# Attention and feed-forward on eight cores: all tiles of the probabilities transposed by DMA, and projection weights loaded in fourths

## The chip, the cores and the metric

The kernel runs on one Trainium2 chip, on eight cores that share nothing but the weights in HBM. Each core computes 1024 of the 8192 tokens (two sequences of 4096). The metric is the device time of the slowest core in microseconds; less is better.

## The reference

`x` is [2, 4096, 2048]. Every token's output is `x + attention(xn) * silu(ffn(xn))`, where `xn` is the layer-normalized token.

```python
q, k, v = xn @ Wq, xn @ Wk, xn @ Wv           # 16 heads of 128
scores = q k^T, masked to 0 <= diff < 2048    # a causal window of 2048 tokens
attn = softmax(scores / sqrt(128))
s = (attn v) @ Wo
xq = activation_quant(rms_norm(xn))           # whole numbers up to 127, with a scale
g = silu(xq @ sign(W_g).T); u = xq @ sign(W_u).T
out = x + s * silu((g * u) @ sign(W_d).T)
```

## The kernel before, in words

A core holds 3072 tokens (24 tiles of 128): its own 1024 and the 2048 ahead of them, which its attention window needs. Every engine has its own list of instructions, in a fixed order, and waits on semaphores. The stages follow each other: normalization with the first projections (to about 290 us), projections with attention (to about 1155 us), gate and up products with the rest of the attention (to about 1510 us), output projection, the remaining gate and up products, and the down projection.

**Weights of the projections.** Wq, Wk and Wv are each cut into four quarters `g` of 512 columns (four heads). A quarter is 4 MB in HBM and 2 MB in SBUF, as the load casts to bf16. `load_quarter` (L1277) brings one with one DMA on the POOL queue. The quarters take turns in two places, WA and WB (`QUARTER`, L89); `FREED` (L93) says how many groups of 16 products (`s_pg`) must be done before the old quarter in a place is no longer used. `project` (L369) waits for the count of `s_w[base]`. In each later quarter the order is K (24 groups), Q (8), V (24).

**Attention.** For each of 16 heads and 8 query tiles there is a block `j` (128 in all) of 128 queries and 2176 keys (17 tiles). Its steps are:

- PE: `scores` (L404), five products into the PSUM tensor `sc`, once the exponential of block j-1 has read that tensor.
- DVE: `maximum` (L743), with the mask; ACT: `exponentials` (L1034) from PSUM into one of two buffers P; DVE: `probabilities` (L734), which divides by the sum (`s_nrm`).
- Transposes of P (queries x keys) to keys x queries: tiles 0 to 7 by a DMA transpose that ACT issues (`transposed_by_dma`, L1052, `s_dt`); tiles 8 to 15 and tile 16 by PE (`transpose_p`, L456) into the PSUM bank `pav`, read from there by ACT or DVE (`evict_part`, L1044 and L756). There are four buffers for the result and two for P, so exponential j waits for both kinds of transposes of j-2.
- PE: `values` (L463) for two blocks at once, into `pav`; DVE: `context` (L764).

**The order of the work** is written out in two lists that every engine walks. `beside_projections` (L133) puts 28 products of the projections to each of 96 blocks: scores after 4 products of a block's stretch, PE's transposes of the block before at +10 and +18, the DMA transpose at +27, and the values of a pair at +23 in every second stretch. `beside_gate` (L158) puts 16 gate and 16 up products to each of the 32 blocks left. There ACT also runs Silu and takes the signs of weights, and as exponential and Silu are in different tables it loads a table for each.

On the ACT queue a DMA transpose is issued in order with ACT's other work: what follows in ACT's list waits until the issue has gone out. On the POOL queue stand, in order, the loads of quarters, of keys and values of the heads (`load_keys`, `load_values`, from HBM, where the projections' results were spilled) and of gate, up and down weights (`load_weights`, 512 KB each). SP stores the spilled keys, queries and values, and the contexts.

Of the kernel before, what the change touches and what calls it, by code (L numbers as in the profile page):

```python
# [9 lines left out]
BF16 = mybir.dt.bfloat16  # L10
# [117 lines left out]
DT = 8  # L128
PARTS = [(8, 16), (16, 17)]
NPART = len(PARTS)  # L130


def beside_projections():  # L133
# [4 lines left out]
    for j in range(96):  # L138
        at[4 + 28 * j] = ("s", j)
        if j < 95:  # L140
            at[4 + 28 * j + 27] = ("d", j)
            for part in range(NPART):
                at[4 + 28 * (j + 1) + 18 - 8 * (NPART - 1 - part)] = ("t", j, part)
# [14 lines left out]
def beside_gate():  # L158
# [3 lines left out]
    for n in range(2 * OP):  # L162
# [62 lines left out]
def build_program():  # L225
# [23 lines left out]
    with contextlib.ExitStack() as stk:  # L249
# [17 lines left out]
        PT = PAV[:].bitcast(BF16)  # L267
# [69 lines left out]
        s_t = sem("s_t")  # L337
        s_pt = sem("s_pt")
# [29 lines left out]
        def _(e):  # L368
            def project(u, k0, k1, m=0):  # L369
# [5 lines left out]
                if k0 == 0:  # L375
                    if (kind, g) == ("k", 0):
                        e.wait_ge(s_wk0[sub], 16)
                    elif (kind, g) == ("q", 0):
                        e.wait_ge(s_w[base], 64)
                    else:  # L380

                        e.wait_ge(s_w[base], 16 * (n if base == WA else n + 1))
# [65 lines left out]
            def bank_free(j, part):  # L448


                if j % 2 == 1 and part == 0 and j >= 3:
                    e.wait_ge(s_cx, (j - 1) // 2)
                elif NPART * j + part > 0:
                    e.wait_ge(s_pt, NPART * j + part)

            def transpose_p(j, part):  # L456
                r0, r1 = PARTS[part]
                if part == 0:
                    e.wait_ge(s_nrm, j + 1)
                bank_free(j, part)  # L460
                transpose_block(PT, p_col(j % 2) + r0 * 128, r1 - r0).then_inc(s_t, 1)
# [129 lines left out]
            for step in beside_projections():  # L591
# [4 lines left out]
                elif step[0] == "t":  # L596
                    transpose_p(*step[1:])
                elif step[0] == "av":
                    values(step[1])
            for step in beside_gate():  # L600
# [6 lines left out]
                elif step[0] == "t":  # L607
                    transpose_p(*step[1:])
# [38 lines left out]
        def _(e):  # L647
# [108 lines left out]
            def evict_part(j, part):  # L756
                r0, r1 = PARTS[part]
                c0 = pt_col(j % 4)
                if part == 0 and j >= 4:
                    e.wait_ge(s_av, j // 2 - 1)  # L760
                e.wait_ge(s_t, NPART * j + part + 1)
                e.tensor_copy(AR[:, c0 + r0 * 128:c0 + r1 * 128], PT[:, 0:(r1 - r0) * 128]).then_inc(s_pt, 1)

# [8 lines left out]
            for step in beside_projections():  # L772
# [88 lines left out]
            for n in range(2 * OP):  # L861
# [9 lines left out]
                if n <= 32:  # L871
                    evict_part(j - 1, 0)
                scaled_gate(n)
                if n <= 32 and NPART == 2:
                    evict_part(j - 1, 1)
# [60 lines left out]
        def _(e):  # L936
# [97 lines left out]
            def exponentials(j):  # L1034
# [3 lines left out]
                if j >= 2:  # L1038
                    e.wait_ge(s_t, NPART * (j - 1))
# [4 lines left out]
            def evict_part(j, part):  # L1044
                r0, r1 = PARTS[part]
                c0 = pt_col(j % 4)
                if part == 0 and j >= 4:
                    e.wait_ge(s_av, j // 2 - 1)
                e.wait_ge(s_t, NPART * j + part + 1)
                e.copy(AR[:, c0 + r0 * 128:c0 + r1 * 128], PT[:, 0:(r1 - r0) * 128]).then_inc(s_pt, 1)  # L1050

# [459 lines left out]
```

## Time and profile before

| | |
|---|---|
| median of 3 runs | 2611.97 us |
| runs | 2611.97, 2599.63, 2863.33 us |
| the profiled execution | 2604.0 us, span of its slowest core 2602.2 us |
| spans of the eight cores | 2575.4 to 2602.2 us |
| granted TensorE clock, mean | 0.985 to 0.991 |
| PE busy / DVE / ACT / POOL | 96% / 48% / 42% / 14% of the span |
| DMA queues, share of 16 engines' span | POOL 34.7%, SP 12.0%, ACT 11.7% |
| DMA transposes | 128, median 4.2 us from issue to landing |
| loads of a quarter, to landing | 2048 KB each: Wv 16.1, Wk 13.2, Wq 19.7 us |
| loads of gate, up, down weights, to landing | 512 KB each: 5.9, 7.3, 6.6 us |

The profile is of one execution, on the slowest core. PE is TensorE's matmul, PEld its weight load, DVE VectorE, ACT ScalarE, POOL GpSimd; ACTq and SPq are the DMA issues on these engines. A time in a row counts from the start of the span. A bracket behind a row tells how long the engine had been idle and what released it.

### The profile page before, as it was taken

The page shows a single profiled execution, that of the slowest core. Times are in us where ns is not written, and L with a number is a line of the kernel's source. Part 1 is how long each engine was busy: PE and PEld are TensorE (multiplying, and loading weights), DVE is VectorE, ACT ScalarE, POOL GpSimd, SP SyncE. Part 2 cuts the span into 40 slices and gives each one's busy share as a digit, 9 for nine tenths or more (in the row PEclk, how much of TensorE's full clock was granted, in tenths as well). Part 3 has the DMA queues.
Part 4 walks back from the last instruction along what each step waited for, and adds up shares of the span by engine and source line. Part 5 has one row for each costly group of instructions (what it writes and reads, how often), then busy time and mean ns, then how long its engine had stood idle before and what let it go on. Part 6 is the DMA issues. An engine that isn't in the chain of part 4 may idle for free.

```text
span 2602.2 us, 37293 instructions; the slowest of 8 cores (2575.4 to 2602.2 us)
## 1 busy us (share of the span) xinstructions
PE 2492.4 (96%) x13185; PEld 1236.8 (48%) x13344; DVE 1259.6 (48%) x2081; ACT 1105.0 (42%) x1032; POOL 371.8 (14%) x454
## 2 busy tenths in 40 slices
PE   6987899999999899999999999999999999999999
PEld 3544354554545455555555444444444444444444
DVE  3464265665656466556666323667667660101011
ACT  4665232333333233357777401544545443333231
POOL 0000000000000000000000000554554551000000
PEclk9998999999999999999999999999999999999999
DMA  8732745535474646746555668556666568767471
GB/s 219 211 122 81 187 90 104 118 70 134 108 127 80 122 94 123 168 126 106 114 114 92 131 128 160 100 89 106 107 114 111 103 116 216 179 143 168 82 172 48
DMA packets 249973, 323.91 MB, mean 124 GB/s; under 512 B 146112, under 2 KB 187584, under 8 KB 245312
## 3 DMA queue, kind: packets, MB, share of 16 engines
q0 software_dynamic: 38432, 163.60, 34.7%
q1 hardware_dynamic: 72736, 99.18, 12.0%
q10 hardware_dynamic: 138624, 58.74, 11.7%
q8 instruction: 112, 1.84, 0.3%
q14 instruction: 69, 0.57, 0.1%
HBM read 358.68 MB, written 63.44 MB: 162 GB/s over the span
## 4 chain that ended last, share of the span: by engine, by line
PE 82%; DMA 5%; DVE 4%; ACT 3%; issue 3%; ACTq 1%; DVEq 0%
PE sc L557 13%; PE sc L624 11%; PE pa L398 10%; PE pa L394 9%; PE pa L557 5%; PE pa L624 4%; DMA AR<-AR 4%; PE pav L473 4%; PE sc L421 4%; PE sc L398 3%; PE pa L494 3%; PE sc L394 3%; PE sc L533 3%; PE pav L557 3%; PE pa L511 3%
## 5 line engine op out<-in xcount | busy, mean ns | idle before, releaser
L1066 ACT ACTIVATE AR<-AR 128x2048 f16<-128x2048 bf16 (+1 forms) x192 | 360.0, 1907 | 286.5 <-DMA AR<-wd 196.2
L398 PE MATMUL pa<-AR 128*128 128x512 bf16 x1536 | 365.0, 385 | 0.1
L557 PE MATMUL sc<-AR 128*128 128x512 f16 x1552 | 341.3, 379 | 0.0
L749 DVE CUSTOM_DVE_ANT_0 sc<-sc,MASK 128x1920 f32<-128x1920 f32 x128 | 277.0, 2164 | 111.4 <-PE sc L421 108.3
L1050 ACT COPY AR<-pav 128x1024 bf16<-128x1024 bf16 x95 | 96.1, 1012 | 518.8 <-PE pav L428 468.5
L624 PE MATMUL sc<-AR 128*128 128x512 bf16 x1254 | 284.7, 379 | 1.4
L1041 ACT ACTIVATE AR<-sc,smx 128x2176 bf16<-128x2176 f32 x128 | 265.9, 2077 | 37.1 <-DMA AR<-AR 30.8
L394 PE MATMUL pa<-AR 128*128 128x512 bf16 x1122 | 264.9, 381 | 1.4
L557 PEld LDWEIGHTS sc<-AR 128*128 128x128 f16 x1552 | 151.9, 98 | 183.0
L398 PEld LDWEIGHTS pa<-AR 128*128 128x128 bf16 x1536 | 144.1, 99 | 153.2 <-issue 7.9
L930 DVE TENSOR_TENSOR AR<-AR,SIL 128x512 f32<-128x512 f32 x32 | 22.0, 688 | 396.7 <-ACT SIL L1142 396.7
L624 PEld LDWEIGHTS sc<-AR 128*128 128x128 bf16 x1280 | 125.2, 98 | 151.0
L394 PEld LDWEIGHTS pa<-AR 128*128 128x128 bf16 x1152 | 107.1, 98 | 112.6 <-issue 1.6
L494 PE MATMUL pa<-AR 128*128 128x512 f16 x640 | 152.7, 379 | 0.1
L428 PE MATMUL pav<-IDN,AR 128*128 128x128 bf16 x1344 | 124.1, 223 | 26.3 <-ACT AR L1050 22.3
L511 PE MATMUL pa<-AR 128*128 128x512 f16 x640 | 148.1, 379 | 0.0
L421 PE MATMUL sc<-AR 128*128 128x512 bf16 (+1 forms) x582 | 130.2, 348 | 13.9 <-ACT AR L1041 10.7
L557 PE MATMUL pa<-AR 128*128 128x512 f16 x608 | 137.4, 379 | 0.0
L473 PE MATMUL pav<-AR 128*128 128x256 bf16 x1024 | 125.6, 277 | 9.7 <-DMA AR<-AR 9.7
L428 PEld LDWEIGHTS pav<-IDN,AR 128*128 128x128 bf16 x1344 | 95.0, 100 | 79.2 <-issue 36.2
L738 DVE RECIPROCAL smx<-smx 128x1 f32<-128x1 f32 x128 | 21.0, 164 | 208.5 <-ACT AR L1041 208.5
L624 PE MATMUL pa<-AR 128*128 128x512 bf16 x502 | 119.9, 379 | 0.5
(121 smaller groups left out, 2957.9 us busy)
## 6 DMA issues: line engine op xcount, KB each, us to landing
AR<-wg POOLq DMA_DIRECT2D x64, 512.0 KB, 5.9
AR<-wu POOLq DMA_DIRECT2D x64, 512.0 KB, 7.3
AR<-wd POOLq DMA_DIRECT2D x64, 512.0 KB, 6.6
AR<-x_tm ACTq DMA_DIRECT2D x16, 1024.0 KB, 8.0
d_v<-AR SPq DMA_DIRECT2D x24, 512.0 KB, 3.8
d_k<-AR SPq DMA_DIRECT2D x24, 512.0 KB, 5.5
AR<-d_k POOLq DMA_DIRECT2D x16, 768.0 KB, 7.4
AR<-d_v POOLq DMA_DIRECT2D x16, 768.0 KB, 8.5
```

The lines of the kernel that those rows point to most:

```text
L394: mm = e.matmul(bank, AR[:, x0:x0 + 128], AR[:, w0:w0 + 512], start=(k == 0), stop=(k == DC - 1))
L398: mm = e.matmul(bank, AR[:, w0:w0 + 128], tokens(0, b if kind == "k" else 4 + b, k), start=(k == 0), stop=(k == DC - 1))
L421: mm = e.matmul(SC[:, b * 512:b * 512 + n], AR[:, q0:q0 + 128], AR[:, c0:c0 + n], start=True, stop=True)
L428: tr = e.transpose(bank[:, r * 128:(r + 1) * 128], AR[:, c0 + r * 128:c0 + (r + 1) * 128], IDN[:])
L473: e.matmul(PAV[:, 0:256], AR[:, v0:v0 + 128], pt[:, r:r + 17:16, :], start=(r == 1), stop=False)
L494: mm = e.matmul(BANK[6], f16(w0, 128), tokens(0, qb, k).bitcast(F16), start=(k == 0), stop=(k == DC - 1))
L511: mm = e.matmul(BANK[7], f16(w0, 128), tokens(0, qb, k).bitcast(F16), start=(k == 0), stop=(k == DC - 1))
L557: mm = e.matmul(BANK[m % 8], f16(w0 + k * 128, 128), a[:, k], start=(k == 0), stop=(k == 7))
L624: mm = e.matmul(BANK[qt], AR[:, q0:q0 + 128], AR[:, w0 + i * 512:w0 + (i + 1) * 512], start=(c == 0 and i == 0), stop=(c == 15 and i == 3))
L749: chain(e.tensor_tensor_reduce(SC[:, 128:2048], SC[:, 128:2048], MASK[:, 128 * t + 128:128 * t + 2048], -SCALE, 3e38, ALU.add, ALU.min, sm ...
L1041: e.activation(AR[:, p0:p0 + KEYS], SC[:, 0:KEYS], AF.Exp, bias=smx[:, c0 + 1:c0 + 2], scale=-1.0, accum_out=smx[:, c0 + 2:c0 + 3]).then_i ...
L1066: e.sign(out, AR[:, w0:w0 + 2048]).then_inc(s_sign, 1)
```

## The change

- PE transposes nothing of P any more: `transpose_p`, `evict_part` on ACT and DVE, their semaphores and their places in both lists go. In their place at +18 stands only the step `n`, at which DVE computes the probabilities. `values` no longer waits for the copies, and waits for the context copy of the pair before, which had used the same bank.
- The DMA transpose of a block takes all 17 tiles (2176 columns) instead of 8.
- A quarter comes as four parts of 512 KB (`load_fourth`), with four times the semaphore count. Beside the projections a part waits for `FREED` plus a number of groups: 0, 4, 8, 12 for Wq and Wk, and 0, 1, 3, 5 for Wv. Keys and values loads stand between the parts, and in two of three rounds the values of the group's last head move ahead of the next Wk quarter.

```diff
-DT = 8
-PARTS = [(8, 16), (16, 17)]
-NPART = len(PARTS)
...
         if j < 95:
             at[4 + 28 * j + 27] = ("d", j)
-            for part in range(NPART):
-                at[4 + 28 * (j + 1) + 18 - 8 * (NPART - 1 - part)] = ("t", j, part)
+            at[4 + 28 * (j + 1) + 18] = ("n", j + 1)
...
-        steps.append(("g", n, 8, 16))
-        if n <= 32:
-            for part, (k0, k1) in enumerate([(0, 12), (12, 16)][2 - NPART:]):
-                steps += [("t", j - 1, part), ("u", n, 0 if part == 0 else k0, k1)]
-        else:
-            steps.append(("u", n, 0, 16))
+        steps += [("g", n, 8, 16), ("u", n, 0, 16)]
...
             def values(p):
                 h, t0 = p // 4, 2 * (p % 4)
-                e.wait_ge(s_pt, NPART * min(2 * p + 3, 128))
                 for j in (2 * p, 2 * p + 1):
                     e.wait_ge(s_dt[j % 4], 16 * (j // 4 + 1))
+                if p > 0:
+                    e.wait_ge(s_cx, p)
...
-                elif step[0] == "t" and step[2] == NPART - 1:
-                    evict_part(*step[1:])
-
-                    probabilities(step[1] + 1)
+                elif step[0] == "n":
+                    probabilities(step[1])
...
-                e.dma_start_transpose(out=AR[:, c0:c0 + DT * 128].rearrange("p (r n) -> p r n", n=128),
-                                      in_=AR[:, p0:p0 + DT * 128]).then_inc(s_dt[j % 4], 16)
+                e.dma_start_transpose(out=AR[:, c0:c0 + KEYS].rearrange("p (r n) -> p r n", n=128),
+                                      in_=AR[:, p0:p0 + KEYS]).then_inc(s_dt[j % 4], 16)
...
-            def load_quarter(kind, g):
+            def load_fourth(kind, g, c, after=0):
+
                 base, n = QUARTER[kind, g]
                 if (kind, g) in FREED:
-                    e.wait_ge(s_pg, FREED[kind, g])
-                e.dma_start(out=AR[:, base:base + 8192],
-                            in_={"k": wk, "v": wv, "q": wq}[kind][g]).then_inc(s_w[base], 16)
+                    e.wait_ge(s_pg, FREED[kind, g] + after)
+                e.dma_start(out=AR[:, base + c * 2048:base + (c + 1) * 2048],
+                            in_={"k": wk, "v": wv, "q": wq}[kind][g, :, c * 2048:(c + 1) * 2048]
+                            ).then_inc(s_w[base], 16)
...
             e.wait_ge(s_x[0], 16)
-            load_quarter("v", 0)
+            for c in range(4):
+                load_fourth("v", 0, c)
...
                 load_values(a)
+                load_fourth("q", g, 0)
                 load_keys(a + 1)
-                load_quarter("q", g)
+                load_fourth("q", g, 1, 4)
...
                 load_values(a + 1)
+                load_fourth("q", g, 2, 8)
+                load_fourth("q", g, 3, 12)
                 load_keys(a + 2)
                 load_values(a + 2)
-                load_quarter("v", g)
+                load_fourth("v", g, 0)
+                load_fourth("v", g, 1, 1)
+                load_fourth("v", g, 2, 3)
                 load_keys(a + 3)
+                load_fourth("v", g, 3, 5)
                 if g < 3:
-                    load_quarter("k", g + 1)
+                    load_values(a + 3)
+                    load_fourth("k", g + 1, 0)
+                    load_fourth("k", g + 1, 1, 4)
+                    load_fourth("k", g + 1, 2, 8)
+                    load_keys(a + 4)
+                    load_fourth("k", g + 1, 3, 12)
                 else:
                     for n in range(4):
                         load_weights(n)
-                load_values(a + 3)
-                load_keys(a + 4)
+                    load_values(a + 3)
+                    load_keys(a + 4)
```

## Rows read from the trace of the kernel before

**Rows 1.** Busy us (count) by engine beside the projections, then clock, DMA share, GB/s.

```profile
290.00:1160.00 870.00, 823.42 (x4841) 439.44 (x4912) 502.89 (x892) 309.59 (x296) 29.60 (x55) 0.97 0.54 114
```

**Rows 2.** Chain of waits, one pair of blocks: start us, us, what.

```profile
502.44 0.92 PE sc L421 x5
...
505.51 0.45 PE pav L428 x8
...
507.69 0.06 PE pav L428
...
511.76 0.92 PE sc L421 x5
...
519.23 0.65 PE sc L421 x3
```

**Rows 3.** Timeline of the same pair, ACT and DVE: start us, us, engine, line, operation.

```profile
502.96 1.25 ACTq L1058 DMA_TRANSPOSE AR<-AR  x1
...
507.00 2.07 ACT L1041 ACTIVATE AR<-sc,smx 128x2176 bf16<-128x2176 f32 x1
...
510.45 1.25 ACTq L1058 DMA_TRANSPOSE AR<-AR  x1
...
515.61 0.14 DVE L752 DVE_READ_ACCUMULATOR2_ANT smx<- 128x1 f32 x1
```

**Rows 4.** Timeline, PE: scores of blocks 0, 89, 90 and 96.

```profile
290.88 1.08 PE L421 MATMUL sc<-AR 128*128 128x512 bf16 x5
...
1096.02 1.08 PE L421 MATMUL sc<-AR 128*128 128x512 bf16 x5
...
1110.32 1.08 PE L421 MATMUL sc<-AR 128*128 128x512 bf16 x4 [0.39 <-ACT AR L1041]
...
1154.08 1.08 PE L421 MATMUL sc<-AR 128*128 128x512 bf16 x5
```

**Rows 5.** Chain of waits, the longest pieces, one of seven.

```profile
416.29 22.48 DMA AR<-AR
```

**Rows 6.** Two transpose issues; landings of single ones issued at 1171.5, 1037.0, 1209.8, 1248.3.

```profile
307.17 10.86 ACTq L1058 DMA_TRANSPOSE AR<-AR  x1
...
1044.44 1.82 ACTq L1058 DMA_TRANSPOSE AR<-AR  x1
...
DMA to landing us min/median/max: 3.1/3.1/3.1
...
DMA to landing us min/median/max: 12.4/12.4/12.4
...
DMA to landing us min/median/max: 8.8/8.8/8.8
...
DMA to landing us min/median/max: 11.2/11.2/11.2
```

**Rows 7.** Timeline beside the gate products, ACT and DVE.

```profile
1190.96 1.50 ACTq L1058 DMA_TRANSPOSE AR<-AR  x1
...
1192.39 0.41 DVE L769 CAST AR<-pav 128x256 bf16<-128x256 f32 x1
1192.72 2.16 DVE L749 CUSTOM_DVE_ANT_0 sc<-sc,MASK 128x1920 f32<-128x1920 f32 x1
...
1195.82 1.28 ACT L1041 ACT_TABLE_LOAD   x1 [2.41 <-DVE smx L752]
...
1202.00 2.16 DVE L749 CUSTOM_DVE_ANT_0 sc<-sc,MASK 128x1920 f32<-128x1920 f32 x1
...
1211.61 2.16 DVE L749 CUSTOM_DVE_ANT_0 sc<-sc,MASK 128x1920 f32<-128x1920 f32 x1
```

**Rows 8.** Timeline of the kernel's start.

```profile
29.22 0.59 PE L394 MATMUL sc<-AR 128*128 128x512 bf16 x1 [1.26 <-DMA AR<-wv]
...
31.74 1.88 DVE L664 BATCH_NORM_STATS2 bn<-AR 128x6 f32<-128x512 f32 x3 [8.98 <-DMA AR<-x_tm]
```

**Rows 9.** DMA issues of a quarter of Wq: count, KB each, median us to landing.

```profile
AR<-wq POOLq DMA_DIRECT2D x3, 2048.0 KB, 19.7
```

More of the change, by code:

```diff
@@ L266, in build_program @@
         BANK = [SC[:, i * 512:(i + 1) * 512] for i in range(5)] + [PAV[:], PA[0][:], PA[1][:]]
-        PT = PAV[:].bitcast(BF16)
         XQT = SIL[:].bitcast(BF16)
@@ L336, in build_program @@
         s_nrm = sem("s_nrm")
-        s_t = sem("s_t")
-        s_pt = sem("s_pt")
         s_dt = [sem(f"s_dt{i}") for i in range(4)]
@@ L380, in project @@
                     else:
-                        e.wait_ge(s_w[base], 16 * (n if base == WA else n + 1))
+                        e.wait_ge(s_w[base], 64 * (n if base == WA else n + 1))
                     if 4 <= m and u < UNIT0:
@@ L446, in transpose_xq @@
                 tr.then_inc(s_tq, 1)
[L448 to L461, printed above, removed]
             def values(p):
                 h, t0 = p // 4, 2 * (p % 4)
-                e.wait_ge(s_pt, NPART * min(2 * p + 3, 128))
                 for j in (2 * p, 2 * p + 1):
                     e.wait_ge(s_dt[j % 4], 16 * (j // 4 + 1))
+                if p > 0:
+                    e.wait_ge(s_cx, p)
                 if p % 4 == 0:
@@ L595, in _ @@
                     scores(step[1])
-                elif step[0] == "t":
-                    transpose_p(*step[1:])
                 elif step[0] == "av":
@@ L606, in _ @@
                     scores(step[1])
-                elif step[0] == "t":
-                    transpose_p(*step[1:])
                 elif step[0] == "av":
@@ L754, in maximum @@
                                        smx[:, c0 + 1:c0 + 2]).then_inc(s_mx, 1)
[L756 to L762, printed above, removed]
             def context(p):
@@ L870, in _ @@
                     maximum(j)
-                if n <= 32:
-                    evict_part(j - 1, 0)
                 scaled_gate(n)
-                if n <= 32 and NPART == 2:
-                    evict_part(j - 1, 1)
             hidden_half(2 * OP - 1)
@@ L1038, in exponentials @@
                 if j >= 2:
-                    e.wait_ge(s_t, NPART * (j - 1))
                     e.wait_ge(s_dt[(j - 2) % 4], 16 * ((j - 2) // 4 + 1))
@@ L1042, in exponentials, with transposed @@
                              accum_out=smx[:, c0 + 2:c0 + 3]).then_inc(s_exp, 1)
[L1044 to L1050, printed above, removed]
-            def transposed_by_dma(j):
+            def transposed(j):
                 e.wait_ge(s_nrm, j + 1)
@@ L1080, in _ @@
                 elif step[0] == "d":
-                    transposed_by_dma(step[1])
-                elif step[0] == "t" and step[2] == 0:
-                    evict_part(*step[1:])
+                    transposed(step[1])
                     exponentials(step[1] + 1)
@@ L1090, in _ @@
                     if n <= 32:
-                        transposed_by_dma(95 + n)
+                        transposed(95 + n)
                     if n < 32:
@@ L1350, in _ @@
                             in_=wq[0, :, c * 2048:(c + 1) * 2048]).then_inc(s_w[WX], 16)
-            load_quarter("k", 1)
+            for c in range(4):
+                load_fourth("k", 1, c)
             e.wait_ge(s_xn, CT)
```

## The prediction

> **What bounds the kernel now.** I read the busy table by stage first, then the chain of waits, then the timeline of single stretches. TensorE (PE) is busy 823.4 of 870 us beside the projections [rows 1], where every block of scores, its softmax and its transposes run between projection products. There the chain is PE's own list of instructions, with no hole: two neighbouring blocks take 519.23 - 502.44 = 16.79 us, of which the nine transposes of a block take 0.45 + 0.06 = 0.51 us [rows 2]. So what is taken off PE there comes off the time. The stage is longer than that pattern, though: the scores of block 0 start at 290.88 and those of block 96 at 1154.08, 863.2 us, where 48 pairs of 16.79 make 805.9 [rows 4]. The missing 57.3 us are stalls. In the chain they are seven pieces of 10 to 25 us put down to the DMA transpose, its landing or its issue. One stands in [rows 5]: issued right behind a quarter of Wv, it took 22.48 us to land. The other transposes land 3.1 us after issue when nothing is beside them [rows 6]. Six of the seven follow a quarter of 2 MB; the seventh, at 1087 us, follows four blocks of gate weights, and that one costs 14.30 - 7.47 = 6.8 us [rows 4] (7.47 is the short interval of a pair). So 50.5 us of stalls hang on quarters.
>
> Beside the gate products it is another chain. From one maximum on DVE to the next, 1192.72 to 1202.00, every step waits for the one before: maximum, table load and exponential on ACT, table load and Silu, the gated product on DVE, next maximum [rows 7]. That is 9.28 us. The next interval is the same ring with the context copy (0.41) ahead of the maximum, 9.61 us [rows 7].
>
> **Part one, PE's transposes go.** 48 pairs x 1.02 = 49.0 us off PE beside the projections. Does something else bound the shorter interval? In the short one PE would need 7.47 - 0.51 = 6.96 us. The serial ring there is scores to end of maximum, 511.76 to 515.75, then 0.2 to start ACT, 2.08 for the exponential and some 0.3 back to PE [rows 2, 3]: 6.6 us. So PE still bounds it, by 0.3 us, and in the long interval by 2. The copies of the transposes (1.0 us of ACT, 0.2 of DVE per block) cost nothing now and go; if a copy now delays the exponential, that helps by 0.1 to 0.3. I take 49, bounds 42 and 52. Beside the gate PE's 33 x 0.51 us are not in the ring. The ring keeps its 18.89 per pair, so they give nothing there, or a few tenths where PE was late for it: 0 to 3 us, and I take 1.
>
> **Part two, the longer DMA transpose.** 17 tiles where 8 were. Alone, an issue takes ACT 1.25 us and lands at 3.1 [rows 3, 6]. The trace has none of 17. Below, only the issue grows (1.25 x 9/8 = 1.4 more): 4.5 us. Above, everything does: 6.6. The exponential that needs the buffer comes 13 us after the issue, and the values products about as late, so either is hidden. The issue itself would be 2.65 us, and ACT has 4.04 us until its next exponential in the long interval and 5.5 in the short one [rows 3]. Hidden, too.
>
> What isn't hidden is an issue that is held. With one 8-tile transpose waiting behind a load, the next issue was held 10.86 us, and ACT with it [rows 6]. So two of 8, 16 tiles, did not fit into what waits for the DMA engines. One of 17 then doesn't fit either, and each issue beside a load should hold ACT until the load is nearly through. Against this stands the issue at 1044.44, held only 0.57 us with another in front that had begun to move [rows 6]: the limit lies close to 16 tiles. I take it that 17 are held. The price, from rows: beside two weight loads an 8-tile transpose lands at 8.8 us, 5.7 later than alone, and beside two loads and one of keys or values at 11.2, 8.1 later [rows 6]. The issue would then end at about 1.25 + 5.7 = 7.0 and 9.3 us. In the gate stage ACT's next table load is due 1195.82 - 1190.96 = 4.9 us after the issue [rows 7]. So it is late by 2.1 or 4.4 us. PE, without its transposes and the wait for their copy, ends the up product some 0.7 us earlier against this ring, and the two loads start as much earlier: 1.4 and 3.7 us late. Of 16 such issues 12 are of the first kind and 4 of the second: 17 + 15 = 32 us lost; bounds 0 (nothing is held) and 12 x 2.4 + 4 x 5.5 = 51. Less the 1 us above: **+31 us in the gate stage**.
>
> Held issues beside the projections: a load of 512 KB takes 19.7 / 4 = 4.9 us at most [rows 9], so an issue right behind one ends by about 6 us. The long interval has 4.04 plus 2 us of PE's slack, the short one 5.5 plus 0.3: nearly nothing is lost. Where loads bunch it is more. Start of the stage (values, keys and one part at once): 1.5 us. Values, part, keys at 585 and 867: 2 together. The four gate weights at 1031, beside which a transpose landed at 12.4 but stalled nothing, as only a second issue would have been held [rows 6]: now exponential about 6.8 late, 2 of slack, 4.8. Token loads at 1078: 1.5. The weights at 1087: the 6.8 of now, and some 5 more, as the first issue is held already and the transpose behind it is twice as long. 0.9 us at the change to the gate stage as now, and 3 for what I haven't seen. Sum **25 us of stalls instead of 57.3: -32**; bounds 12 and 55.
>
> **Part three, quarters in four parts.** The POOL queue gets 30 more issues of about half a us each; it idles for hundreds. Behind a waiting part stand keys and values. Set against their needs, in groups of 16 products: keys of the third head of a group come behind the part at +12 groups (product 192 of the stage) and are needed at product 452. The tightest is the last part of Wv, released at +5 groups of the 8 after which it is needed, 48 products or 13 us ahead; a 512 KB load takes below 10. No stall, but only 3 us spare, three times.
>
> A rule speaks against the parts. The Trainium skill, "DMA: Bandwidth & Descriptors", Rules for kernel authors, wants at least 1 MiB per DMA for bandwidth, and the same page's fit under Anatomy of one DMA (2.0 us plus bytes at 436 GB/s) would make 12.8 us of four parts where one quarter is 6.8, an estimate. That would lengthen loads that nothing waits for, so it would change the sum only if the last part of Wv came late. This trace shows a quarter landing at 19.7 us, far from either.
>
> At the start of the kernel the Wv quarter is split, too. PE's first product waits for it (29.22) [rows 8]. Beside its large packets DVE waits 8.98 us for the next token load [rows 8]; with an even share of the engines I let that come 3 us sooner, and the quarter as much later. I take 3 us later for PE, kept to stage end; bounds -1 and 7.
>
> **Sum.** Profiled execution 2604.0 us (span 2602.2, slowest core): - 49 - 32 + 31 + 3 = 2557. The median of the runs is 2612, the lowest 2599.6, so this execution is in their middle, and I take 2557 for the median, too. That is 1.8 to 2.1% less.
>
> **Rivals.**
> 1. Forecast, chance 0.53: PE's 49 us come, the quarter stalls go, held issues give back 31 in the gate stage. 2535 to 2580.
> 2. Nothing is held, chance 0.25. For it: 0.57 us at 1044.44; against it: 10.86 and six like it. Then the gate stage gives 1 instead of taking 31, and the stalls fall to about 15: 2604 - 49 - 42 - 1 + 3 = 2515. The skill's "DMA: Bandwidth & Descriptors", Queues, rings and completion order, has each DMA engine alternate between queues by packets, by which a held issue would be let go after a few packets of the load and the time would be near this one. The landing of 8.8 us beside two loads, near their end, speaks against it.
> 3. Small packets starve behind parts as behind quarters, chance 0.15. The bytes are the same, and a transpose with twice the packets meets four loads instead of one. If each of the 32 parts beside the projections stalls 1.25 us on the mean, 40 of the 50 us come back: 2596.
> 4. Slower, chance 0.07. The 17-tile transpose costs more than in proportion, so that its issue takes D us each time. Beyond 4.9 it delays each of 33 gate intervals, beyond 5.8 each short one and beyond 6 each long one beside the projections, 48 of each. Losses pass the gains (81 - 3, counting the gate's 31 as part of them) at D = 6.2: 33 x 1.3 + 48 x 0.4 + 48 x 0.2 = 72. At D = 7 it is 69 + 58 + 48 = 175, and the time 2604 - 78 + 175 = 2701. Only an issue of 1.25 us for 8 tiles, linear so far, speaks against it.
>
> **Range and chances.** A measurement here tells about 2% (52 us) from no change, so faster by that is below 2552. 2510 to 2598 holds rivals 1 and 3 nearly whole and most of 2: 0.8. Faster by over 2%: 0.25 of the forecast's 0.53, and 0.24 of rival 2: 0.49. Within: 0.28 + 0.01 + 0.15 = 0.44. Slower: 0.07. Faster at all is all but rival 4.
>
> **What would show it.** PE: a pair of intervals of 15.8 us beside the projections; longer means the ring or an issue bounds it. ACT's transpose issue: 2.65 us alone, about 7 in the gate stage behind weight loads (2.65 everywhere: rival 2; over 5 everywhere: rival 4). Gate intervals: 9.3 and about 11 in turn. Stalls in the chain: none of 10 us behind a part of a quarter; the two behind gate weights remain, at 1031 new. First product near 32 us. The prediction fails if held issues cost ACT in each interval, or if the last part of Wv lands late (PE waiting for weights at the 8th group after a release).

## The result: slower, by 3.5%

The changed kernel takes 2706.99, 2890.15 and 2951.39 us in three runs, beside a median of 2611.97 before. In the last two, as in one run of the kernel before, one die had a lowered clock; such runs are left out of all ratios, so the comparison rests on 2706.99 and two more undisturbed runs of 2700.84 and 2680.83 us, and the ratio is **1.0347, 95% interval 1.021 to 1.0484**. The profiled execution took 2706.99 us where 2557 had been forecast and 2598 was the top of the range.

Of the profile after, here are the page's head, the share of the chain of waits by engine, the queue that carries the transposes, and the fastest and the slowest core:

```profile
span 2705.4 us, 34059 instructions; the slowest of 8 cores (2610.1 to 2705.4 us)
...
PE 2475.2 (91%) x12192; PEld 1180.2 (44%) x12192; DVE 1206.6 (45%) x1920; ACT 1017.7 (38%) x937; POOL 388.3 (14%) x484
...
PE 65%; DMA 9%; issue 8%; ACTq 7%; ACT 7%; DVE 5%; DVEq 0%; POOL 0%; POOLq 0%; SPq 0%
...
q10 hardware_dynamic: 286080, 96.49, 24.1%
...
core 6: 2610.1 us, clock 0.982
core 7: 2705.4 us, clock 0.964
```

PE did less and waited more, the share of the DMA engines that the ACT queue takes doubled (11.7% before), and the cores now differ by 95 us where they differed by 27. So a part of the loss is no fixed cost per block; it strikes some cores more often.

**Where the time went.** I cut each core's time at three exponentials on ACT: block 0, block 96 (the first beside the gate products) and block 127 (the last). On core 7 they start at 303.06, 1232.90 and 1557.18 us; on core 4 before, in the same way, at 296.8, 1158.5 and 1453.0.

| slowest core, us | before | after | difference | forecast |
|---|---|---|---|---|
| to the exponential of block 0 | 296.8 | 303.1 | +6 | +3 |
| beside the projections (0 to 96) | 861.7 | 929.8 | +68 | -81 |
| beside the gate (96 to 127) | 294.5 | 324.3 | +30 | +31 |
| the rest | 1149.2 | 1148.2 | -1 | 0 |

The sum is 103.2 us, the whole difference of the spans. The second row is what failed, by 149 us. On the mean of the eight cores that stage went from 852.9 to 872.6 us (835.7 to 929.8 by core), where the forecast makes 772.

PE's gain is there where nothing disturbs. Chain of waits on core 7, scores of three neighbouring blocks and a values product:

```profile
562.12 0.92 PE sc L407 x5
...
569.09 0.92 PE sc L407 x5
...
574.97 1.75 PE pav L445 x16
...
577.91 0.93 PE sc L407 x5
```

A pair is 577.91 - 562.12 = 15.79 us, 16.79 before [rows 2]. 48 such pairs would be 758 us; this I call the pattern, and what a stage takes beyond it, stalls. The stage is 172 longer than that on core 7, and 115 on the mean. These two rows are the shares of the chain by line, over the stage, first before (297 to 1158 us), then after (303 to 1233):

```profile
by line: PE pa L398 29.6%; PE pa L394 26.8%; DMA AR<-AR 12.3%; PE sc L421 9.0%; PE pav L473 8.8%; PE pav L428 4.9%; ACTq L1058 2.4%; ACT AR L1041 2.3%; issue 1.4%; ACT AR L1050 0.6%; DVE AR L740 0.6%; PE pa L494 0.4%; PE pav L478 0.3%; PE p
```

```profile
by line: DMA AR<-AR 18.1%; PE pa L384 16.8%; PE pa L380 16.7%; ACTq L1003 16.6%; ACT AR L994 8.1%; PE sc L407 7.0%; PE pav L445 6.0%; DVE sc L717 3.7%; issue 2.8%; DVE AR L708 1.9%; DVE smx L706 0.5%; DVE smx L720 0.3%; DVE sc L720 0.2%; PE
...
808.42 27.41 DMA AR<-AR
1122.21 37.28 DMA AR<-AR
```

The issue of the transpose on ACT went from 2.4% of 861 us (21 us) to 16.6% of 930 (154 us), a transposition's landing from 106 to 168 us, and the exponentials (L994) came onto the chain with them. Both kinds, in the timeline of ACT:

```profile
795.90 8.91 ACTq L1003 DMA_TRANSPOSE AR<-AR  x1
804.97 2.07 ACT L994 ACTIVATE AR<-sc,smx 128x2176 bf16<-128x2176 f32 x1 [10.36 <-issue]
...
808.42 17.14 ACTq L1003 DMA_TRANSPOSE AR<-AR  x1
825.90 2.08 ACT L994 ACTIVATE AR<-sc,smx 128x2176 bf16<-128x2176 f32 x1 [18.76 <-DMA AR<-AR]
```

First the exponential waits because ACT is still issuing. Then the issue itself takes 17 us, and the exponential after it waits for a transposition to land. The line L1003 over this stage (issue in ns, then landing), and four windows on core 7, the last three columns being the mean granted clock, the share of the DMA engines and GB/s:

```profile
L1003 ACTq DMA_TRANSPOSE AR<-AR x96: 2022/3170/24903, 308.1 to 1226.7; - x96
...
DMA to landing us min/median/max: 4.5/7.3/37.3
```

```profile
303.06:1232.90 929.84, 796.84 (x4021) 393.30 (x4020) 472.20 (x792) 218.67 (x198) 38.69 (x72) 0.93 0.88 136
...
560.00:576.00 16.00, 16.00 (x88) 8.25 (x86) 9.75 (x17) 4.33 (x4) 0.00 (x0) 1.00 0.47 100
...
795.00:835.00 40.00, 24.52 (x112) 11.20 (x110) 15.01 (x24) 4.33 (x4) 1.59 (x3) 0.83 1.30 94
...
808.00:814.00 6.00, 6.00 (x24) 2.49 (x23) 4.69 (x8) 0.00 (x0) 0.00 (x0) 0.78 1.27 15
```

A quiet pair moves 100 GB/s at 47% of the DMA engines. The 40 us around the collision at 808 move as much, 94 GB/s, at a share of 1.30 (the share adds up the times of packets, of which an engine can have more than one at a time, so it passes 1), and 6 us of them only 15 GB/s. Keys, a spill and two transpositions are in flight together there, and their packets are slow: the mean packet of a transposition took 0.022 us in the quiet pair and 0.116 in these 40 us. Over the stage the share rose from 0.54 [rows 1] to 0.88, for only some 20% more bytes in a microsecond.

Not all of the 172 us is waiting. PE waited for 132.7 us in this stage (the rows stand in the section on the steps), and its own work took the other 39 longer: 796.84 us busy, at a mean granted clock of 0.93. The clock falls where PE waits, as e3 shows below.

### The profile page after: what moved, and what is told of

Its sections match the earlier page's. It is cut to its first block, busy times and chain, and to the rows that moved or that the text cites. A ratio compares the mean times of both kernels' runs of the same rounds, so it can differ in the third digit from the quotient of the medians.

```text
span 2705.4 us, 34059 instructions; the slowest of 8 cores (2610.1 to 2705.4 us)
## 1 busy us (share of the span) xinstructions
PE 2475.2 (91%) x12192; PEld 1180.2 (44%) x12192; DVE 1206.6 (45%) x1920; ACT 1017.7 (38%) x937; POOL 388.3 (14%) x484
## 4 chain that ended last, share of the span: by engine, by line
PE 65%; DMA 9%; issue 8%; ACTq 7%; ACT 7%; DVE 5%; DVEq 0%; POOL 0%; POOLq 0%; SPq 0%
PE sc L529 12%; PE sc L592 10%; ACTq L1003 7%; DMA AR<-AR 6%; PE pa L384 6%; PE pa L380 6%; PE pa L529 5%; PE pa L592 4%; ACT AR L994 3%; PE sc L384 3%; PE sc L407 3%; DVE sc L717 3%; PE sc L505 3%; PE pav L529 2%; PE pav L445 2%
## 5 line engine op out<-in xcount | busy, mean ns | idle before, releaser
L994 ACT ACTIVATE AR<-sc,smx 128x2176 bf16<-128x2176 f32 x128 | 265.5, 2074 | 711.6 <-DVE smx L720 345.1
L407 PE MATMUL sc<-AR 128*128 128x512 bf16 (+1 forms) x640 | 152.7, 373 | 154.8 <-ACT AR L994 150.5
L592 PE MATMUL sc<-AR 128*128 128x512 bf16 x1280 | 286.5, 379 | 0.0
L384 PEld LDWEIGHTS pa<-AR 128*128 128x128 bf16 x1536 | 150.2, 100 | 177.4 <-issue 16.2
L592 PEld LDWEIGHTS sc<-AR 128*128 128x128 bf16 x1280 | 125.2, 98 | 151.0
L380 PEld LDWEIGHTS pa<-AR 128*128 128x128 bf16 x1152 | 113.2, 100 | 135.0 <-issue 14.7
L407 PEld LDWEIGHTS sc<-AR 128*128 128x128 bf16 x640 | 62.0, 101 | 248.1 <-issue 189.8
L445 PEld LDWEIGHTS pav<-AR 128*128 128x128 bf16 x1024 | 102.3, 100 | 47.0 <-issue 20.5
L384 PE MATMUL sc<-AR 128*128 128x512 bf16 x512 | 117.8, 388 | 0.0
```

Source lines behind the costliest of these rows:

```text
L380: mm = e.matmul(bank, AR[:, x0:x0 + 128], AR[:, w0:w0 + 512], start=(k == 0), stop=(k == DC - 1))
L384: mm = e.matmul(bank, AR[:, w0:w0 + 128], tokens(0, b if kind == "k" else 4 + b, k), start=(k == 0), stop=(k == DC - 1))
L407: mm = e.matmul(SC[:, b * 512:b * 512 + n], AR[:, q0:q0 + 128], AR[:, c0:c0 + n], start=True, stop=True)
L445: e.matmul(PAV[:, 0:256], AR[:, v0:v0 + 128], pt[:, r:r + 17:16, :], start=(r == 1), stop=False)
L592: mm = e.matmul(BANK[qt], AR[:, q0:q0 + 128], AR[:, w0 + i * 512:w0 + (i + 1) * 512], start=(c == 0 and i == 0), stop=(c == 15 and i == 3))
L994: e.activation(AR[:, p0:p0 + KEYS], SC[:, 0:KEYS], AF.Exp, bias=smx[:, c0 + 1:c0 + 2], scale=-1.0, accum_out=smx[:, c0 + 2:c0 + 3]).then_i ...
```

## The experiments

Theory L says that the length of the transposition costs the time, P that the parts do; H, that an issue held on ACT costs because the exponentials stand behind it; C, that a transposition crawls beside other traffic, whoever issues it. The stage lengths in this table are read as above, smallest to largest of eight cores with the mean in brackets. "Phased" is told with e9. The ratio is to the kernel before on the same chip; e4 has none, and its profiled run took 2694.13 us.

| kernel | beside projections | gate (mean) | ratio, 95% |
|---|---|---|---|
| before | 840 to 863 (853) | 294.5 | |
| after | 836 to 930 (873) | 324.2 | 1.0347, 1.021 to 1.0484 |
| e1: 17 tiles, whole quarters | 850 to 913 (881) | 326.4 | 1.03, 1.0218 to 1.0381 |
| e2: 8 tiles, fourths | 814 to 827 (820) | 294.5 | 0.9862, 0.9785 to 0.9939 |
| e3: 17, fourths, issued by SP | 784 to 843 (815) | 292.1 | 0.9844, 0.9789 to 0.9899 |
| e4: 12, whole quarters, one part on PE | 921 to 944 (928) | 294.1 | none |
| e5: 17, tiny parts | 781 to 844 (811) | 326.9 | 1.0034, 0.9998 to 1.0071 |
| e6: 8 + 9, fourths | 841 to 886 (858) | 322.1 | 1.015, 1.0053 to 1.0247 |
| e7: 12, fourths | 837 to 851 (843) | 298.5 | 0.9977, 0.9927 to 1.0026 |
| e8: 8, fourths, SP | 810 to 817 (813) | 294.3 | 0.9841, 0.9715 to 0.9966 |
| e9: 17, fourths, SP, phased | 775 to 797 (785) | 292.7 | 0.9771, 0.9705 to 0.9838 |
| e10: 17, fourths, ACT, phased | 830 to 873 (850) | 331.4 | 1.0182, 1.0097 to 1.0266 |
| e11: 8, fourths, SP, phased | 804.0 to 804.2 | 294.3 | 0.9801, 0.9749 to 0.9852 |
| e12: 12, fourths, SP, phased | 783 to 798 (790) | 293.9 | 0.9765, 0.9713 to 0.9816 |

### Each half alone

**e1** is the changed kernel with the quarters, their waits and their order as before.

```diff
-                        e.wait_ge(s_w[base], 64 * (n if base == WA else n + 1))
+                        e.wait_ge(s_w[base], 16 * (n if base == WA else n + 1))
...
-            for c in range(4):
-                load_fourth("k", 1, c)
+            load_quarter("k", 1)
```

> The change with its first half alone: 17 tiles by DMA, quarters loaded whole as before. Theory L (the length of the transpose is what costs: it is held on ACT beside any load and it crawls while loads run): the quarters still stall and by more than before, 2680 to 2740 us; gate stage 30 us longer than before. Theory P (the parts are what costs: the same bytes spread over the whole stage meet more transposes): the stage beside the projections gets its 49 us and keeps some 60 us of stalls, near 2604 - 49 + 31 + 10 = 2596 us.

**e2** is the kernel before with the fourths of the change, their waits and their order.

> The kernel before with the second half of the change alone: 8 tiles by DMA, quarters in four parts. Theory L: most of the 50 us of stalls behind quarters go and nothing is held in the gate stage, 2555 to 2580 us. Theory P: transposes meet four parts for one quarter, 2610 to 2650 us.

The long transposition alone loses 3% (e1), the fourths alone win 1.4% (e2). Both came out as theory L had it. The fourths take 33 us off the stage on the mean of the cores, the size that the forecast had for all stalls (-32); but only with 8 tiles. With 17, whole quarters or fourths make 881 or 873, 9 us apart. So L, and the parts are not what made it slow.

### Who issues

**e3** is the changed kernel with `transposed` called by SP at the same places of both lists.

```diff
                 elif step[0] == "d":
-                    transposed(step[1])
                     exponentials(step[1] + 1)
...
-                    if n <= 32:
-                        transposed(95 + n)
...
+                elif step[0] == "d":
+                    transposed(step[1])
...
+                if step[0] == "g" and step[3] == DC and step[1] <= 32:
+                    transposed(95 + step[1])
```

> The changed kernel with the transposes issued from SP's queue instead of ACT's, at the same places of the list; same tiles, same loads. Theory H (what costs is that a held issue keeps ACT from its next exponential): gate intervals back to 9.5 us (30 us gained) and the stage beside the projections 30 to 60 us shorter, 2610 to 2645 us. Theory C (what costs is the crawling transfer itself, which exponential and values wait for): the gate stage gains its 30 us, as its needs come late, but beside the projections less than 15 us, 2660 to 2680 us.

The gate stage falls to 292.1, below the 294.5 of before, and the stage beside the projections from 873 to 815 on the mean: 90 us in all hang on ACT's being the issuer. That is theory H, with a time even below its 2610 (2561 to 2585 us). The same DMAs are hardly quicker, as the slowest core's line shows (issue in ns, who waited, landing):

```profile
L1118 SPq DMA_TRANSPOSE AR<-AR x128: 1915/3400/16778, 313.5 to 1434.9; - x128
...
  ACT AR L994: 151.9, 17
...
DMA to landing us min/median/max: 4.4/6.0/22.0
```

They are held as long as on ACT, but SP holds nothing that PE needs soon. The Trainium skill ("DMA: Bandwidth & Descriptors", Issuing engines are not separate DMA queues) says that all issuers share the same 16 DMA engines, and that another one saves only the sequencer's time to initiate, which it calls usually small. The trace agrees on the first: whoever issues, the median landing of a core is 6.7 us (ACT) or 6.3 (SP) on the mean of the cores. On the second it does not: the issue has a median of 3.4 us in the line above where the landing has 6.0, and taking it off ACT gave back 90 of the 145 us that the two stages had lost. 57 us of stalls over the pattern stay beside the projections, and most are landings. This is one on core 3, in the chain of waits:

```profile
401.47 25.99 DMA AR<-AR
...
427.70 3.57 PE pav L445 x16
```

```profile
405.00:440.00 35.00, 21.44 (x100) 10.31 (x98) 11.20 (x20) 4.33 (x4) 2.13 (x4) 0.80 1.32 94
...
427.70:431.30 3.60, 3.60 (x19) 2.54 (x20) 0.95 (x2) 2.01 (x2) 0.00 (x0) 0.50 1.38 79
```

The values product after it takes 3.57 us where the undisturbed one above took 1.75. The windows, 35 us around it and the product alone, have a mean granted clock of 0.80 and of 0.50: PE had waited since about 414, and the clock had fallen to its lower level, 1.2 GHz, when the product ran. A stall costs more than its length.

### Between 8 and 17 tiles

**e4** sets DT = 12 in the kernel before, with one part for PE.

```diff
-DT = 8
-PARTS = [(8, 16), (16, 17)]
+DT = 12
+PARTS = [(12, 17)]
```

> The kernel before with 12 tiles by DMA and 5 by PE, quarters whole. If an issue is held once it is longer than what fits (between 8 and 17 tiles), 12 tiles fit: the gate stage stays at 9.5 us per interval, issues alone 1.9 us. Beside the projections PE saves 4 x 0.057 x 96 = 22 us; stalls behind quarters stay or grow by up to 20. 2580 to 2605 us by theory H; theory L lets the stalls grow with the length, 40 us more for half the way to 17 tiles: 2620 to 2640 us.

The gate stage is 294, so in this order 12 tiles cost nothing there. Beside the projections it came out worse than either, and for a reason of its own. Chain of waits:

```profile
510.94 0.29 PE pav L428 x5
...
511.32 0.04 ACT AR L1050
...
511.90 2.18 ACT AR L1041 x2
...
514.22 1.08 PE sc L421 x5
```

With one part, PE's transposes stand at +18 and ACT's copy of them directly ahead of the exponential in ACT's list. So scores wait for exponential, exponential for copy, copy for PE. The quiet pair is 17.65 us, 0.86 more than before, which makes 41 of the 75 us that the stage is longer than before. The other 34 are stalls, and as the order of the work differs too, this kernel can't say whether the tiles bring them.

**e7** keeps the two parts at their places: DT = 12, PARTS = [(12, 16), (16, 17)], in e2.

> Eight tiles by DMA become twelve in the kernel with fourths (PE's parts are tiles 12 to 15 and tile 16, at the same places as before). PE saves 96 x 4 x 0.057 = 22 us beside the projections. If a transposition of 12 still fits behind nothing else and is not held: gate 294 as with 8 tiles, stage beside the projections 795 to 815, median 2550 to 2575. Rival (stalls grow with each tile, from 8 on): stage 830 or more, gate above 300, median 2590 or more. It also shows whether the 922 to 944 us of the 12-tile kernel before came from its copy standing ahead of the exponential: then they don't come back here.

The quiet pair is 16.34 us (784 for the stage), so e4's long pair came from its order. But 59 us of stalls stand on the mean of the cores, where e2 with 8 tiles has 14. Stalls grow with the tiles from 8 on, as the rival had it. In the gate stage 12 tiles lose 4 us, 17 lose 30.

**e6** issues the 17 tiles as two DMAs from ACT, the second behind the exponential (behind the sign in the gate stage).

```diff
-                    transposed(step[1])
+                    transposed(step[1], 0, 8)
                     exponentials(step[1] + 1)
+                    transposed(step[1], 8, 17)
```

> The changed kernel with each transposition of 17 tiles issued by ACT as two DMAs, 8 tiles where the one was issued and 9 behind the exponential (behind Silu and the sign in the gate stage). Theory F (what matters is that one instruction finds no room in the queue): neither is held for long, the gate stage goes from 325 back to 295 to 305 and the stage beside the projections from 836 to 930 down to 790 to 840. Median 2555 to 2610. Rival T (the total in the queue counts, and the second piece finds the first still in it beside a load): the gate stage stays at 315 or more and the stage beside the projections above 840; median above 2650.

The gate stage stays at 322, and the stage beside the projections at 858 (873 with one piece): rival T. Over both pieces the line reads:

```profile
L1002 ACTq DMA_TRANSPOSE AR<-AR x256: 1231/1315/12872, 299.4 to 1513.2; - x128
...
  ACT AR L994: 272.9, 29
```

Either piece alone takes 1.2 to 1.3 us to issue, yet ACT's issues add up to 497 to 542 us on the eight cores, near the 531 to 640 of one piece (e2 has 175 to 196). What counts is mostly the total that is issued, not the size of one instruction.

I sorted the 96 issues of the stage by whether packets of the POOL queue were in flight during the issue or within 1 us ahead. "Alone" has neither POOL nor SP packets:

| issue, us | alone, median | beside POOL: median, upper quarter, longest |
|---|---|---|
| before, 8 tiles, core 4 | 1.25 | 1.56, 2.74, 10.9 |
| e7, 12 tiles, core 0 | 1.45 | 2.54, 4.00, 14.8 |
| after, 17 tiles, core 7 | 2.43 | 6.47, 9.58, 24.9 |
| e3, 17 tiles on SP, core 4 | 2.30 | 5.47, 7.76, 16.8 |

### What it collides with

**e5** cuts the 32 parts beside the projections to a sixteenth; it leaves out the rest of those weights.

```diff
-                e.dma_start(out=AR[:, base + c * 2048:base + (c + 1) * 2048],
...
+                w = 2048 if (kind, g) not in FREED or (kind, g) == ("k", 1) else 128
+                e.dma_start(out=AR[:, base + c * 2048:base + c * 2048 + w],
```

> The changed kernel in which each of the 32 parts beside the projections brings only 128 of its 2048 columns (32 KB instead of 512), so most of the weights used there are stale. Theory C (the 17-tile transposes crawl, and their issues are held, beside the parts): with the parts nearly gone the stage beside the projections falls from 836 to 930 us to 765 to 795, near the pattern's 756; the gate stage, whose loads are untouched, stays at 320 to 328. Median about 2545 to 2580. Rival (the stalls come from keys, values and spills, or from the length of the transposes alone): the stage stays above 820 and the median above 2620.

The stage falls by 61 us on the mean, 1.9 for each part, and the quiet pair is back at 15.78; but the expected span is passed (781 to 844, not 765 to 795), and the time is 1.0034 of before (2621 to 2633 us), the rival's. So the parts make about half of the 115 us, and neither theory is the whole. The other half is left beside keys, values, stores and gate weights. The longest piece of the chain on the slowest core stands beside gate weights and token loads:

```profile
1034.36 43.09 DMA AR<-AR
```

The longest landings also tell the cores apart. In the three kernels that issue 17 tiles at once on ACT without phasing (after, e1, e5), it is 35 to 50 us on each of the cores 1, 3, 5 and 7, and 21 to 26 us on each of 0, 2, 4 and 6. All cores run the same program, which points to something outside a core's own list; what it is, no run here shows.

**e9** and **e10** attack the overlap itself: a load of the POOL queue waits until the transposition issued ahead of its release has landed, and each load for a later one than the load before. e9 is that on e3, e10 on the changed kernel.

```diff
+            last = -1
...
+            def landed(j):
+                nonlocal last
+                last = max(j, last + 1)
+                e.wait_ge(s_dt[last % 4], 16 * (last // 4 + 1))
...
                     e.wait_ge(s_pg, FREED[kind, g] + after)
+                    x = 16 * (FREED[kind, g] + after - UNIT0)
+                    if x > 31:
+                        landed((x - 31) // 28)
...
+                if 0 < h < 13:
+                    landed(8 * h - 10 if h >= 2 else 0)
```

The loads of values and of the first gate weights wait in the same way, and the last part of a Wv quarter now stands ahead of the keys behind it.

> The kernel with 17 tiles, fourths and the transposes issued by SP, in which each of the POOL queue's loads beside the projections also waits until the transposition issued ahead of its release has landed, each load for a later one than the load before, so that a load begins in the gap between two transposes. Theory C (a transposition crawls only while a load is in flight): the stage beside the projections falls from 784 to 843 us to 765 to 795, and stays alike on all cores; median 2500 to 2540. Rival (a transposition of 17 crawls with any other traffic, spills as well, or a load now comes late): stage 800 or more, median 2560 or more.

The stage is 775 to 797 us, 27 over the pattern on the mean where e3 had 57, the cores are within 22 us of each other, and the time is 0.9771 of before: theory C for the most part, at 2534 to 2554 us somewhat over its 2500 to 2540. In the slowest core's timeline, the exponentials of blocks 0 and 96 and the line of the issues:

```profile
299.29 2.07 ACT L994 ACTIVATE AR<-sc,smx 128x2176 bf16<-128x2176 f32 x1
...
1090.48 2.07 ACT L994 ACTIVATE AR<-sc,smx 128x2176 bf16<-128x2176 f32 x1 [5.72 <-DVE smx L720]
```

```profile
L1118 SPq DMA_TRANSPOSE AR<-AR x128: 1922/3604/12750, 302.7 to 1387.8; - x128
```

The issues are held as in e3 (median 3.6 us), and the median landing is no shorter (6.6 us on the mean of the cores, 6.3 in e3); but of the 96 landings of the stage only 6 take over 13 us on the mean of the cores, where e3 has 11, and the stalls are 27 us, not 57. The price of the waits, PE's time for a late Wv, is one wait of 1.8 us:

```profile
PE pa L380 <- DMA AR<-wv: 1.8, 1, 1.8
```

> The changed kernel (issues on ACT) with the same waits for landed transposes on the POOL queue. Theory C: the stage beside the projections falls from 836 to 930 us to 770 to 810, since what holds an issue is the load beside it; the gate stage, where nothing is changed, keeps its 322 to 328. Median 2550 to 2590. Rival (an issue of 17 tiles on ACT costs in every interval, load or not): pairs stay at 16.1 to 17.1 us and the stage above 830; median above 2610.

On ACT the same waits win 23 us on the mean instead of 30, the median pair stays at 16.4 to 16.9 us by core, and the gate stage is not better (331 on the mean). The load is out of the transposition that it waited for, but in the way of the next one's issue, and now in more intervals (60 of 96 issues have POOL packets beside them on core 3, 44 in the changed kernel on the same core). ACT's timeline shows such an issue, and one alone:

```profile
454.53 2.06 ACTq L1003 DMA_TRANSPOSE AR<-AR  x1
...
480.45 6.27 ACTq L1003 DMA_TRANSPOSE AR<-AR  x1
487.16 2.07 ACT L994 ACTIVATE AR<-sc,smx 128x2176 bf16<-128x2176 f32 x1 [8.00 <-issue]
```

The rival's numbers held, its reason only in part: a pair is not longer "load or not". Of the pairs of all eight cores, the 133 in which each issue took below 3 us have a median of 15.78 us, the other 627 of 17.11. With 17 tiles on ACT a load costs an exponential its time, wherever in the interval it stands.

### Which length is best

**e8** is e2 with the issue on SP. **e11** and **e12** are e8 with the phased loads and 8 or 12 tiles.

> Eight tiles and fourths, with the transposes issued by SP instead of ACT. Theory H (a held issue costs because exponentials stand behind it): with 8 tiles little is held beside parts, so little is to be had: the stage goes from 814 to 827 to 808 to 820, the one interval of 16 to 19 us at the four gate weights shrinks, gate stays 294; median 2565 to 2582. Rival (the order of ACT's and SP's queues itself matters, whatever the length): 20 us or more come off here as well.

> Eight tiles, fourths, issues on SP, and the same waits on the POOL queue. The stage was 810 to 817 where the pattern alone is 806; so at most 10 us are to be had: median within 10 us of 2585, the stage 807 to 815. If a load comes late by its wait, the stage grows above 820, and the same fault sits in the kernels with 17 tiles.

> Twelve tiles by DMA, five by PE in two parts, fourths, issues on SP, the same waits on the POOL queue. The pattern is 16.34 us a pair, 784 for the stage. Theory C: stage 790 to 805, between 8 and 17 tiles, median 2545 to 2565. Rival (each tile beyond 8 brings stalls of its own): stage 825 or more.

e8 gains 7 us over e2 on the mean: with 8 tiles nearly nothing is held. e11 takes what was left, more than expected, and shows a stage without a stall. These are the chain's shares over the stage on its slowest core, and the stage as a window:

```profile
by line: PE pa L398 40.4%; PE pa L394 30.9%; PE sc L421 11.0%; PE pav L473 10.2%; PE pav L428 6.0%; PE pa L494 0.4%; PE pav L478 0.3%; PE pav L476 0.3%; ACT AR L1041 0.3%; PE pa L511 0.2%; issue 0.0%
```

```profile
299.70:1103.70 804.00, 802.93 (x4873) 432.11 (x4872) 498.78 (x886) 305.62 (x294) 41.03 (x76) 1.00 0.61 123
```

No DMA and no issue stand on the chain, all eight cores take 804.0 to 804.2 us, and the granted clock is 1.00, where the kernel before had 0.97 [rows 1]. With 12 tiles the stage is 790, 6 over its pattern; with 17 it is 785, 27 over. So the tiles from 12 on bring PE's 26 us and give back 21. e12 came out at the low end of what theory C expected: with phased loads and issues on SP, the tiles from 8 to 12 bring hardly any stalls. The ratios of e9, e11 and e12 lie within each other's intervals, so none of them is shown to be the best. All three beat the kernel before, by 2.0 to 2.4%, and by the quotient of the ratios the changed kernel, by 5 to 6%.

## Why the prediction failed, by its own steps

- **PE's transposes (-49): right where nothing is held.** A quiet pair is 15.79 us; forecast 15.8. That the ring and a 17-tile issue alone fit beneath it held as well: 2.43 us alone against 2.65 forecast. But in the changed kernel the median pair is 16.2 to 17.1 us by core, where e3 and e5 have 15.8 on every core: held issues reach most of the pairs, which the prediction had named as a sign of its failing.
- **The gate stage (+31): right, +30.** In ACT's timeline, an issue without and one behind weight loads, then the maximum of three neighbouring blocks on DVE:

```profile
1301.34 2.45 ACTq L1003 DMA_TRANSPOSE AR<-AR  x1
...
1305.81 1.28 ACT L994 ACT_TABLE_LOAD   x1 [2.02 <-DVE smx L720]
...
1310.56 5.65 ACTq L1003 DMA_TRANSPOSE AR<-AR  x1
...
1316.63 1.28 ACT L994 ACT_TABLE_LOAD   x1 [3.62 <-issue]
```

```profile
1302.77 2.16 DVE L717 CUSTOM_DVE_ANT_0 sc<-sc,MASK 128x1920 f32<-128x1920 f32 x1
...
1312.33 2.16 DVE L717 CUSTOM_DVE_ANT_0 sc<-sc,MASK 128x1920 f32<-128x1920 f32 x1
...
1322.81 2.16 DVE L717 CUSTOM_DVE_ANT_0 sc<-sc,MASK 128x1920 f32<-128x1920 f32 x1
```

  The intervals are 9.56 and 10.48 us, as the table load waits for a held issue in the second. Forecast were 9.3 and about 11, from an issue of 7. The 16 held issues of core 7 take 4.6 to 9.1 us, where 7.0 and 9.3 were forecast. e3 shows the cause: with SP as the issuer the 30 us are gone.
- **Stalls beside the projections (57.3 to 25, -32): wrong, they are 172 on this core and 115 on the mean.** Two steps of that part failed.

  The first is "an issue right behind one ends by about 6 us ... nearly nothing is lost". The median was well forecast (6.47 beside POOL packets), but one in four takes over 9.6, and the room was 5.8 to 6. I had priced the room against a 512 KB load alone. A load that shares the engines with a transposition takes longer itself, and both grow. ACT's issue went from 21 to 154 us of the chain, and moving it (e3) gave back 58 in this stage.

  The second is "none of 10 us behind a part of a quarter": the chain on core 7 has six pieces of 17 to 27 us beside parts, and one of 37 beside keys, token loads and gate weights. I had read the seven stalls of before as a matter of 2 MB loads, so that smaller loads would end them. With 8 tiles that is mostly so (e2: 853 to 820, 14 us of stalls left). But the stall is made by the overlap of both, and the change doubled the transposition's side while it cut the load's. On the mean of the cores the stalls are 47 us before and 14 with fourths alone, but 123 with 17 tiles alone (e1) and 115 with both. I took the first difference for a gain that would stay with any length of the transposition.

  What the prediction had left out altogether is the clock: on core 7, 39 of the 172 us are PE's own work at a lower granted clock.
- **The last part of Wv in time: right.** All that PE waited for in the stage on core 7 (us in total, times, longest) is the exponential and a late transposition; no weights are in it:

```profile
PE sc L407 <- ACT AR L994: 115.0, 23, 19.2
PE pav L445 <- DMA AR<-AR: 17.7, 6, 5.4
```

- **Start (+3): +6 to the first exponential.** The first product of the quarter starts at 31.36 us (forecast near 32), 2.1 later than before. On the mean of the cores the first exponential starts 3.2 us later (297.7, 294.5 before); why core 7 has 6 I have not traced.

```profile
31.36 3.14 PE L380 MATMUL sc<-AR 128*128 128x512 bf16 x7 [3.32 <-DMA AR<-wv]
```

- **The rivals.** Rival 3 named the mechanism (packets of a transposition starve behind parts), but priced a part at 1.25 us; e5 gives 1.9, and the parts are half of it. Rival 4 had the sign, and its 2701 us for an issue of 7 us each time lie near the 2707 measured by luck: the median issue is 3.2. The loss comes from the upper quarter, and from landings. Rival 2, and with it what the prediction drew from the rule of the Trainium skill that each DMA engine alternates between queues by packets ("DMA: Bandwidth & Descriptors", Queues, rings and completion order), would have let a held issue go early; the trace does not bear that consequence out, with 6.47 us beside loads against 2.43 alone.
- **The rule that I let speak against the parts**, at least 1 MiB per DMA (the Trainium skill, "DMA: Bandwidth & Descriptors", Rules for kernel authors), did not decide: parts of 512 KB, alone, made the kernel 1.4% faster (e2), and PE waited for no weights there either.

**What stays open.** Why a transposition and other transfers slow each other so far that 40 us at a share of 1.30 move no more than 94 GB/s. It was not separated whether their packets disturb each other on a core's own engines or whether the neighbouring cores' traffic takes part, as the difference between even and odd cores suggests. Nor is it known what the 27 us of e9 meet one by one.

## What to carry to other kernels

A DMA whose issue is held holds the engine that issues it, so a long one belongs on a queue that has nothing urgent behind it; here that was worth 90 us, more than the work it was to replace. Two kinds of DMA that share the engines are priced together, not one by one: smaller loads gave 33 us beside short transpositions and 9 beside long ones. So ask what the change does to each side of an overlap, and try each half of the change alone. Where an order of work is written out, put loads into the gaps between the transfers that the critical path waits for, and look at the spread between the cores, which shows collisions before the chain does.

## What the runs showed of the hardware

- A DMA transpose's issue is not linear in its tiles: 1.25 us for 8, 1.45 for 12, 2.43 for 17, each alone on the queue. Beside loads it is 1.56, 2.54 and 6.47.
- Two transposes of 8 and 9 tiles are held like one of 17 (gate stage 322 us against 324).
- 17 tiles land 4.4 us after issue at best, 8 tiles 3.0. Beside loads and spills of the same core, up to 50 us were seen (core 3 of the changed kernel). In the 40 us around one such stall the DMA engines' share was 1.30 and 94 GB/s were moved, in 6 us of them 15 GB/s.
- The values product behind a stall of 26 us ran at half speed, 3.57 against 1.75 us, at a granted clock of 0.50. A stage without a stall has 1.00 (e11), one with 133 us of waits 0.93 (core 7 of the changed kernel).
